# Three groups of TensorE transposes in a layer step, written as matrix products with the identity

### What is the reference?

```python
o = jax.nn.silu(g) * o.reshape(b, s, d)              # o: normalised output of the heads
o = o @ wo.T + bo
x = _ln(src + o, n0_g, n0_b, 1e-05)
h = jax.nn.gelu(x @ fc1_w.T + fc1_b, approximate=False)
h = _ln(h, ln_ffn_g, ln_ffn_b, 1e-06)
h = h @ fc2_w.T + fc2_b
h_next = h_before + _ln(x + h, n1_g, n1_b, 1e-05)
xf = _layernorm(h_next)
shared_out = _swiglu(xf @ shared_gate_up.T) @ shared_down.T
logits = xf @ gate_w.T                               # the experts' choice follows from these
```

### What does the change do?

In `turn_out`, `turn_hat` and `turn_rows` the call of `transpose` becomes a call of `matmul` with the same three operands: the block to be turned as the stationary one, the identity as the moving one. `turn_back` has that form already. Nothing else differs.

```diff
@@ turn_out @@
-last = nc.tensor.transpose(banks[0][:, c * P:(c + 1) * P], og[:, b % 2, c].rearrange("p h d -> p (h d)"), ident[:])
+last = nc.tensor.matmul(banks[0][:, c * P:(c + 1) * P], og[:, b % 2, c].rearrange("p h d -> p (h d)"), ident[:], start=True, stop=True)
@@ turn_hat @@
-last = nc.tensor.transpose(banks[0][:, c * P:(c + 1) * P], x_pre[:, c, :], ident[:])
+last = nc.tensor.matmul(banks[0][:, c * P:(c + 1) * P], x_pre[:, c, :], ident[:], start=True, stop=True)
@@ turn_rows @@
-last = nc.tensor.transpose(banks[4][:, c * P:(c + 1) * P], xr[:, b % NX, c, 0:D], ident[:])
+last = nc.tensor.matmul(banks[4][:, c * P:(c + 1) * P], xr[:, b % NX, c, 0:D], ident[:], start=True, stop=True)
```

### What does the profiler show before the change?

One profiled execution on the slowest core, in us unless ns is written; L12 is line 12 of the kernel. 1 busy time (PEld: TensorE's weight loads), 2 busy tenths in 40 slices (PEclk: granted clock), 3 DMA queues, 4 the chain that ended last, 5 costly groups with the idle time before them and its releaser, 6 DMA issues. The chain is left out here.

```text
span 1405.1 us, 24609 instructions
## 1 busy us (share of the span) xinstructions
PE 1051.2 (75%) x7100; PEld 788.2 (56%) x7100; DVE 857.7 (61%) x3520; ACT 811.4 (58%) x1742; POOL 671.8 (48%) x728
## 2 busy tenths in 40 slices
PE   5999999989761889894775768998999527767620
PEld 3455454545341889893444557787778415655520
DVE  3467676767563444444884357888886545555558
ACT  3988897988821666652443079999988302322210
POOL 1022424242432455453554003888888847777740
PEclk8999999999975999997999868888887559999965
DMA  3211412120114677762442211222111156666657
GB/s 124 74 58 52 158 44 59 35 67 21 48 35 147 191 212 234 222 199 90 137 153 93 69 35 49 68 66 65 48 30 31 36 136 180 177 184 181 179 163 235
DMA packets 101989, 154.14 MB, mean 110 GB/s; under 512 B 19136, under 2 KB 81168, under 8 KB 101600
## 3 DMA queue, kind: packets, MB, share of 16 engines
q1 hardware_dynamic: 80064, 119.95, 29.1%
q0 software_dynamic: 18176, 29.96, 6.3%
q10 hardware_dynamic: 3616, 2.66, 0.7%
HBM read 101.57 MB, written 50.85 MB: 108 GB/s over the span
## 5 line engine op out<-in xcount | busy, mean ns | idle before, releaser
L758 ACT ACTIVATE arena<-v_all,hq 128x325 f32<-128x325 f32 x656 | 302.3, 552 | 0.0
L1339 POOL DMA_INDIRECT y_d<-y_t,goal_u x152 | 147.3, 969 | 63.1 <-issue 38.6
L1309 POOL DMA_INDIRECT xs_d<-xr,slot_u x144 | 152.6, 1060 | 39.5 <-issue 39.1
L485 POOL DMA_INDIRECT y_d<-arena,goal_u x96 | 95.9, 999 | 115.6 <-issue 85.1
L583 PE MATMUL bank<-arena,wa 128*32 128x325 f32 x1312 | 146.3, 453 | 0.0
L465 POOL DMA_INDIRECT xs_d<-xq,pos_u x96 | 100.2, 1044 | 36.7 <-issue 27.3
L456 POOL TENSOR_TENSOR rs<-ve,neghalf 128x3 f32<-128x3 f32 x16 | 14.1, 878 | 177.7 <-DVE ve L869 177.7
L690 PE MATMUL bank<-arena 128*128 128x128 f32 x768 | 94.9, 278 | 0.4 <-ACT arena L796 0.4
L1503 PE MATMUL bank<-w_t,h_t 128*128 128x128 f32 x304 | 54.4, 303 | 53.0 <-DVE h_t L1875 52.7
L690 PEld LDWEIGHTS bank<-arena 128*128 128x128 f32 x768 | 90.9, 195 | 0.7 <-ACT arena L796 0.7
L1496 PE MATMUL bank<-xT_t,w_t 128*128 128x256 f32 x304 | 83.1, 397 | 1.9 <-issue 1.2
(11 more groups left out here) (312 smaller groups left out, 2815.6 us busy)
## 6 DMA issues: line engine op xcount, KB each, us to landing
arena<-in_w SPq DMA_DIRECT2D x48, 578.0 KB
w_t<-in_w SPq DMA_DIRECT2D x76, 192.0 KB
x_t<-xs_d SPq DMA_DIRECT2D x76, 131.0 KB
yg<-y_d SPq DMA_DIRECT2D x16, 576.0 KB, 5.1
v_all<-in_patches SPq DMA_DIRECT2D x16, 492.5 KB
arena<-xs_d SPq DMA_DIRECT2D x48, 130.0 KB
arena<-y_d SPq DMA_DIRECT2D x16, 384.0 KB
o_d<-arena SPq DMA_DIRECT2D x16, 204.0 KB
```

Of the source, the lines that this page charges most:

```text
L485: pool.indirect_dma_start(y_d, at, y_sb[:, i % NYS, j * D:(j + 1) * D], None).then_inc(y_saved[i % NYS].sem, 16)
L758: last = nc.scalar.activation(th[:, (NQUAD * b + q) % NQ, n - first, :], hk[:, b % 2, :], ACT.Tanh, bias=hq[:, b % 2, GROUPS[n]:GROUPS[n] ...
L1309: pool.indirect_dma_start(xs1_d, at, xr[0:rows, b % NX, n // K1, :], None).then_inc(put1[b % NX].sem, 16)
L1339: pool.indirect_dma_start(y1_d, at, y_t[:, i % NYS, j * D:(j + 1) * D], None).then_inc(y1_saved[i % NYS].sem, 16)
```

### What were the times without the change?

| | us |
|---|---|
| median of 3 runs (1397.17 to 1400.14) | 1399.35 |
| profiled execution, its own time | 1406.86 |
| span of its profile | 1405.1 |
| TensorE matmul busy (75% of the span) | 1051.2 |
| VectorE busy (61%) | 857.7 |
| ScalarE busy (58%) | 811.4 |
| GpSimd busy (48%) | 671.8 |

### Faster or slower?

Slower: a run takes 0.63% more time than it did.

| | before | after |
|---|---|---|
| median, us | 1399.81 (6 runs) | 1409.67 (6 runs) |
| ratio after to before | | 1.0063, 95% interval 1.0046 to 1.0080 |
| profiled execution, its own time | 1406.86 | 1409.90 |
| its span | 1405.1 | 1408.2 |
| PE busy | 1051.2 | 1064.4 |

What follows compares the result with a forecast made beforehand. GpSimd and TensorE were both taken as near their limit in the pass without experts. 1.0 to 1.2 us a step over 13 full steps made 13 to 15 us, less 2 us for the clock: 1411 us, range 1400 to 1419.

Steps and rivals of the forecast that it cites:

- GpSimd set the full steps before, with TensorE close behind: Pass without experts: waits from 900 to 940 us lie wholly on GpSimd, while TensorE is busy 37.23 of 40 us.
- The price of a turning: TensorE: as products turn_hat gains 0.61 us at half clock, turn_out and turn_rows 0.34 us each at full; 1.3 a step.
- The latency from turning to x1T: Pass without experts: TensorE's wait for x1T through ScalarE, 1.23 us a step, is not shortened by a slower turning.
- A full step grows by 1.0 to 1.2 us, and the clock gives back only 2 us in all: Pass without experts: 1.3 us a step less 0.13 to 0.3 slack; 13 to 15 us over 13 steps, less 2.
- The way to the other side: Clock full before first widen saves TensorE over 1.5 us a step; GpSimd sets it, about 1396 us; chance of faster 0.09.

Runs made afterwards that it cites:

- run 24: Not a follow-up run: the words say that TensorE had run 24 single-column matmuls in 2.9 us, in the kernel before.

### Why was the prediction right?

**The main cause.** The change adds nine matmul records a step, each with its weight load, to TensorE's in-order list. In the pass without experts that list was just below the list of GpSimd, which set the step, and so it became the one that sets it. Writing the turnings with twice the transposes instead, with no product in them, gave about the same loss (1408.9 us against 1400.9 before, and 1410.1 against 1401.8 a second time; the change 1409.7 against 1399.8, and 1409.1 against 1401.8), which shows that the number of records is what costs. The loss lies where the records are: the pass went from 301.5 to 311.6 us in the profiles, and the median of the kernel rose by 9.9 us.

**GpSimd set the full steps before, with TensorE close behind: right.** From 900 to 940 us the chain of waits lay wholly on GpSimd before and on TensorE and ScalarE after. Taking three records a step out of the kernel before, by writing `turn_back` as a transpose, left twelve steps at 210.8 us (210.7 before) and the whole at a ratio of 1.0005.

**The price of a turning: right at the full clock, too low at half.** At the full clock three blocks as products took 0.83 us, as transposes 0.49 us. `turn_hat` was to gain 0.61 us at half clock; it takes 1.65 us there, where it took 0.87 to 0.90, so it gains 0.75 or more. And the turnings did not keep to their stretches: for `turn_hat` the clock was up in three of the twelve full steps before the change, and `turn_rows`, which was to stand in the fast stretch, took 1.34 to 1.38 us in four of them after it. The Trainium skill, "TensorE: Matmul & The Clock Gate", section Terms, has the transpose mode as four times faster for fp32; in this case's traces it is half the records and 1.7 times in duration, so the measurement decides.

**The latency from turning to x1T (the turned tile that ScalarE copies out and the first `widen` reads) would not change: right.** TensorE's wait for x1T is 1.23 us a step before and after. A rival held that only `turn_hat` matters, since ScalarE waits for it; with `turn_hat` alone as products the kernel took 1405.5 us, about half of the loss, and with `turn_out` and `turn_rows` alone 1405.1 us.

**A full step grows by 1.0 to 1.2 us, and the clock gives back only 2 us in all: this term was mis-sized.** Over the twelve full steps, from the fourth `turn_hat` to the sixteenth, a step grew by 0.54 us (17.56 to 18.10). Nine records were to cost 1.3 us a step, with `turn_hat` at half clock; after the change `turn_hat` found the clock up in nine of twelve steps (0.94 us instead of 1.65), and the granted clock over the full steps was 0.85 instead of 0.81. By those clocks TensorE spent, by estimate, 80 us of the twelve steps at half clock before (twice 0.19 of 210.7 us) and 65 us after (twice 0.15 of 217.2 us); 15 us less at half clock are 7.5 us of work at the full one, 0.6 us a step, where the prediction took off 2 us for the whole pass. The forecast had 11 to 13 us from 13 full steps and nothing from elsewhere; the twelve full steps brought 6.5 us, and the ramp of the first steps and the tail brought 2.3 and 1.3 us. That the forecast of 1411 us was only 1.3 us high is therefore in part luck: two errors of several us went against each other.

**The way to the other side, that the clock comes back early enough to save over 1.5 us a step and leave GpSimd alone to set it: too large.** The clock gave back some 0.6 us a step, less than the records cost, and the time rose instead of falling to 1396 us. The rival had the clock back before the first `widen`, the product right behind `turn_hat`. With `turn_hat` alone as products the mean clock of the whole kernel was 0.8742, as before (0.8749), and with `turn_out` and `turn_rows` alone it was 0.8799. In that second run the full steps grew by only 0.18 us with six records more in each, while the clock over them rose from 0.81 to 0.85. The whole pass still grew by 5.6 us in the profile, and the ratio of the times, 1.0014 (0.9997 to 1.0031), leaves open anything from nothing to 4 us.

**Do products bring it back where transposes don't?** In part. With the transposes doubled the mean clock was 0.8780 and 0.8797 in two sets of six executions, with products 0.8822 in both; the full steps took 18.43 and 18.26 us against 18.10 and 18.08. The Trainium skill, "TensorE: Matmul & The Clock Gate", section Part 4: PE-mode transpose, states that transposes don't count as TensorE being busy in the same way. By that rule the traces agree in direction. But doubling the transposes raised the clock a little too, `turn_hat` alone as products did not raise it, and in the medians the difference is 1.0 us, below what was resolved. Why the clock rises with the turnings of the fast stretch and not with that of the slow one stays open; a longer step also shifts the steps against the moments at which the clock changes, and no run held that still.

### What carries over to other kernels?

Before adding work to an engine, ask by how much its in-order list is shorter than the step that another engine sets: here three records more in a step of 17.6 us (0.4 us at the full clock, 0.75 us at half) already brought TensorE into the chain in some steps, and removing three was worth nothing while adding nine cost 9.9 us. Count the ramp and the tail too, where the step that hides the work isn't full: they brought 3.6 of the 10.2 us. Price an fp32 turning by its records, three against six for three blocks (0.49 against 0.83 us), and prefer the transpose unless TensorE has room. And when work is added to an engine whose clock is granted only in part, read the clock anew: here it gave back, by estimate, about half of what the records cost in the full steps.

### What did the runs show of the hardware?

TensorE's clock fell while it was busy throughout. These are windows of 1 us of TensorE alone in the kernel before (width, PE busy, granted clock, DMA share, GB/s):

```profile
930.00:931.00 1.00, 1.00 (x11) 1.00 0.26 98
931.00:932.00 1.00, 1.00 (x11) 1.00 0.00 0
932.00:933.00 1.00, 1.00 (x8) 0.64 0.20 67
933.00:934.00 1.00, 1.00 (x6) 0.50 0.19 63
```

What TensorE did before it fell is in the timeline of the same kernel:

```profile
929.65 2.90 PE L1421 MATMUL bank<-ones,ffsq 128*128 128x1 f32 x24
```

It had run 24 matmuls with a single moving column in 2.9 us, recorded as fully busy, and the clock went from 2.4 to 1.2 GHz while the last of them ran: they ended at 932.55 us, and the window from 932 to 933 already has a mean clock of 0.64. Whether the single columns caused it was not tried. After the change the same 24 matmuls ran before every `turn_hat`, and it still found the clock up in nine of twelve steps.

After the change the steps fall into a pattern of three. The starts of `turn_hat` in its timeline:

```profile
951.89 0.94 PE L1386 MATMUL bank<-ident,x_pre 128*128 128x128 f32 x6 [0.42 <-ACT x_pre L1527]
...
970.53 1.65 PE L1386 MATMUL bank<-ident,x_pre 128*128 128x128 f32 x6
...
988.77 0.94 PE L1386 MATMUL bank<-ident,x_pre 128*128 128x128 f32 x6
```

With 934.14 and 1006.49 on either side the distances are 17.75, 18.64, 18.24 and 17.72 us. A second profiled execution of the same code repeated them (17.74, 18.63, 18.24, 17.71). The slow stretches of the clock follow the same pattern: about 3.5 us in one step and about 7 us in the two others. It looks as if the step length and the clock's slow stretches settled into one another, but this was not tested. While GpSimd set the step, the full steps ran from 16.8 to 18.1 us in no such order; and with the transposes doubled, when TensorE's list was longer too, they ran from 17.1 to 19.1 us in one execution and from 16.8 to 19.1 us in the other, without this pattern. So a long TensorE list alone doesn't bring it about.
